# Back-edge hints on the pair loops of a graph network kernel

### What is the reference?

```
for l in range(3):                       # message layers
    m = relu(concat([x[dst], x[src], edge_attr]) @ msg_w[l] + msg_b[l])
    agg = segment_sum(m, dst)
    x = relu(concat([x, agg]) @ upd_w[l] + upd_b[l])
h = layernorm(x0 + x)
e = h
for r in range(2):                       # relational layers
    W = einsum('rb,bio->rio', coef, bases)
    hproj = einsum('ni,rio->rno', e, W)
    e = segment_sum(hproj[etype, src], dst) + e @ wself + bias
out = layernorm(h + e)
```

### Which lines change?

The six loops over pairs are written with a call that takes `hint_back_edge=True`, the framework's hint for the branch that closes a loop, in place of the engine's plain `Fori`. The loop over groups (`eng.Fori(1, NG)`), the inner loops over further windows, the steps, and all loops of GpSimd and SyncE stay as they were. Bounds and bodies are the same.

```
@@ pipeline
             if STEPS:
-                with eng.Fori(0, STEPS) as i:
+                with nc.Fori(0, STEPS, engines=[eng.engine], hint_back_edge=True) as i:
                     pair(i)
                 with eng.Fori(1, NG) as g:
-                    with eng.Fori(g * SEG - SEG + STEPS, g * SEG) as i:
+                    with nc.Fori(g * SEG - SEG + STEPS, g * SEG, engines=[eng.engine], hint_back_edge=True) as i:
                         pair(i)
                     for x, step in enumerate(steps):
...
-            with eng.Fori((NG - 1) * SEG + STEPS if STEPS else 0, PAIRS - 1) as i:
+            with nc.Fori((NG - 1) * SEG + STEPS if STEPS else 0, PAIRS - 1, engines=[eng.engine], hint_back_edge=True) as i:
                 pair(i)
@@ rel_pipeline
             if STEPS:
-                with eng.Fori(1, STEPS + 1) as i:
+                with nc.Fori(1, STEPS + 1, engines=[eng.engine], hint_back_edge=True) as i:
                     pair(i)
                 with eng.Fori(1, NG) as g:
-                    with eng.Fori(g * SEG - SEG + STEPS + 1, g * SEG + 1) as i:
+                    with nc.Fori(g * SEG - SEG + STEPS + 1, g * SEG + 1, engines=[eng.engine], hint_back_edge=True) as i:
                         pair(i)
...
-            with eng.Fori((NG - 1) * SEG + STEPS + 1 if STEPS else 1, PAIRS - 1) as i:
+            with nc.Fori((NG - 1) * SEG + STEPS + 1 if STEPS else 1, PAIRS - 1, engines=[eng.engine], hint_back_edge=True) as i:
                 pair(i)
```

### Where does the old version spend its time?

One profiled execution on the slowest core, in us unless ns is written; L12 is line 12 of the kernel. 1 busy time (PEld: TensorE's weight loads), 2 busy tenths in 40 slices (PEclk: granted clock), 3 DMA queues, 4 the chain that ended last, 5 costly groups with the idle time before them and its releaser, 6 DMA issues.

```text
span 8839.6 us, 217409 instructions
## 1 busy us (share of the span) xinstructions
PE 7545.4 (85%) x68964; PEld 6015.6 (68%) x68965; DVE 6518.1 (74%) x9686; ACT 2916.8 (33%) x3763; POOL 6488.6 (73%) x6855
## 2 busy tenths in 40 slices
PE   6888888878888888888888887888888888888887
PEld 5777777767777776666677765666666666666666
DVE  6776777767766777766677767777888778888887
ACT  3444434444443443444444442111111122222222
POOL 5777777767777776777777775777777767777776
PEclk9999999999999999999999998888899888888888
DMA  4333333323333333333333331222222211111111
GB/s 94 74 72 72 73 73 72 73 67 73 72 72 72 72 74 68 70 75 77 76 77 74 79 79 34 43 43 43 39 38 43 43 38 35 35 35 35 35 34 33
DMA packets 716266, 527.72 MB, mean 60 GB/s; under 512 B 315359, under 2 KB 518212, under 8 KB 715942
## 3 DMA queue, kind: packets, MB, share of 16 engines
q0 software_dynamic: 218880, 224.57, 13.8%
q1 hardware_dynamic: 457576, 268.92, 12.4%
q10 hardware_dynamic: 39648, 32.12, 1.1%
HBM read 490.74 MB, written 32.62 MB: 59 GB/s over the span
## 4 chain that ended last, share of the span: by engine, by line
POOL 42%; PE 27%; issue 20%; DVE 5%; DVEq 2%; DMA 2%; ACT 2%; POOLq 0%; ACTq 0%; SPq 0%
POOL gath L566 42%; PE found L811 15%; PE pre L827 3%; PE sums L802 3%; PE pre L794 2%; DVEq L426 1%; PE x_sums L802 1%; PE step_ps L951 1%; DMA gath<-rel_table,idx 1%; PE pre L864 1%; DVE picked L1040 1%; DVE hot L1060 1%; DVE mask L1033 0%; DMA gath<-msg_table,idx 0%; PE step_ps L893 0%
## 5 line engine op out<-in xcount | busy, mean ns | idle before, releaser
L566 POOL DMA_INDIRECT gath<-msg_table,idx x4104 | 3894.9, 949 | 1409.8 <-issue 1305.7
L811 PE MATMUL found<-b,mask 128*128 128x256 bf16 x38220 | 4449.5, 278 | 455.5 <-DVE picked L1040 411.3
L811 PEld LDWEIGHTS found<-b,mask 128*128 128x128 bf16 x38220 | 3789.4, 102 | 1442.7 <-issue 619.4
L566 POOL DMA_INDIRECT gath<-rel_table,idx x2736 | 2590.9, 947 | 919.1 <-issue 896.4
L1033 DVE TENSOR_TENSOR mask<-col_ps,row 128x1664 bf16<-128x1664 f32 x982 | 1849.2, 1883 | 201.9 <-DMA row<-row_dram 201.3
L802 PEld LDWEIGHTS sums<-m,hot 128*128 128x128 f32 x7840 | 998.4, 199 | 300.6 <-issue 189.7
L1060 DVE TENSOR_TENSOR hot<-col_ps,dst_rel 128x1024 fp32r<-128x1024 f32 x980 | 1190.7, 1215 | 12.8 <-PE sums L802 12.3
L802 PE MATMUL sums<-m,hot 128*128 128x128 f32 x7840 | 1112.4, 287 | 62.8 <-issue 37.2
L827 PE MATMUL pre<-w_e_diag,attr 128*128 (+1 forms) x1176 | 713.5, 691 | 421.2 <-issue 404.3
L616 ACT ACTIVATE apart<-places,minus_place 128x1024 bf16<-128x1024 int16 x588 | 675.3, 1148 | 993.9 <-DMA places<-place_dram 834.3
L749 ACT ACTIVATE pre<-gath 128x512 f32 (+1 forms) x392 | 235.8, 602 | 1879.1 <-SPq L485 1002.1
(11 more groups left out here) (135 smaller groups left out, 4621.8 us busy)
## 6 DMA issues: line engine op xcount, KB each, us to landing
places<-place_dram SPq DMA_DIRECT2D x588, 256.0 KB
gath<-msg_table,idx POOLq DMA_INDIRECT x4104
row<-row_dram SPq DMA_DIRECT2D x982, 64.0 KB
gath<-rel_table,idx POOLq DMA_INDIRECT x2736
attr<-in_edge_attr SPq DMA_DIRECT2D x588, 64.0 KB
rel_table<-rel_buffer ACTq DMA_DIRECT2D x98, 256.0 KB
idx<-in_src SPq DMA_DIRECT2D x588, 4.0 KB
idx<-rel_sb SPq DMA_DIRECT2D x392, 4.0 KB
```

Source lines behind the costliest of these rows:

```text
L566: pool.indirect_dma_start(gath[:, b * TILES + u, :], None, table, bass.IndirectOffsetOnAxis(ap=idx[b][:, u:u + 1], axis=0)).then_inc(S["ga ...
L811: last = nc.tensor.matmul(found[:, 0:wins * D], mask[q][:, i, :], b3[:, k, CANDIDATES * i:CANDIDATES * i + wins, :].rearrange("p w d -> p ...
```

### What were the times without the change?

| | before |
|---|---|
| median of 3 runs | 8840.75 us (8839.05 to 8842.48) |
| profiled execution | 8841.43 us, its span 8839.6 us |
| mean granted TensorE clock | 0.922 |
| TensorE matmul busy | 7545.4 us (85%) |
| VectorE busy | 6518.1 us (74%) |
| GpSimd busy | 6488.6 us (73%) |
| ScalarE busy | 2916.8 us (33%) |
| chain that ended last | POOL 42%, PE 27%, issue 20%, DVE 5% |

### What was expected?

GpSimd's gather issue was taken as the bound. Layer 3 would give 12 us and layer ends perhaps 2, less the hint's instruction: about 5 us net, so 8,836 us, range 8,805 to 8,850.

### Faster or slower?

The edit hardly moved the run time (+0.27%).

The changed kernel takes 8863.6 us (8860.25 to 8869.66, 12 runs) against 8840.7 us for the kernel before in the same runs: 1.0027 times the time, 95% interval 1.0019 to 1.0035, 23 us slower. The range of the prediction ended at 8850.

The account below looks back on a forecast made before the run.

Parts of the forecast that it names:

- GpSimd's issue rate binds layers 1 and 2 and the relational layers: Layers 1, 2 and both relational layers: GpSimd issues gathers at full rate, 272 or 273 per 340 us window.
- The closing branch costs TensorE at most 0.15 us: Loops over pairs, TensorE: the closing branch costs at most about 0.15 us more than plain program order.
- No stall of microseconds at a loop's closing branch: Closing branch of the loops over pairs: no fetch stall of microseconds seen there.
- The hint saves 0.15 us on 80 passes of layer 3, 12 us, and its own instruction falls in slack: Message layer 3: 0.15 us on some 80 pairs, 12 us before the hint's instruction, which costs in slack elsewhere.
- The strongest way to the other side: VectorE or ScalarE branch stalls, about a microsecond per pair: 40 us of waits go, 8,800 us; chance of over 0.2% faster 0.25.

### Why was the prediction wrong?

**The main cause of the loss is TensorE's own path in message layer 3.** That layer's norm and table steps hold TensorE up, it then works off its backlog through nearly the whole hinted loop without waiting for GpSimd, and anything that a pass gains there goes to the end. The hints add 0.15 us to each pass: over 52 measured passes the loops took 816.8 us instead of 808.8 (817.4 in a second trace), the idle time ahead of the first matmul of a pass 0.54 us instead of 0.41. TensorE's own hint is 0.11 us of it; the rest is VectorE's and ScalarE's, which let TensorE wait longer for VectorE's row. The last gather of the message layers started 19.1 of the 23.1 us late that the last gather of all did. With the hint on TensorE alone the kernel lost 12.9 us, with it on VectorE and ScalarE alone 7.2, and with it on all three 22 to 23. The loops are a third of the loss; a comparable part, 4.3 to 8.2 us, lies in the stretches of steps between them, where TensorE ran longer at 1.2 GHz.

Point by point:

- *GpSimd's issue rate binds layers 1 and 2 and the relational layers, and no change to the others will be seen there.* Right within about 6 us (8 in a second pair of traces). 273 gathers in 340 us after, 272 before; the first norm step of layer 3 came 1.9 us later, and the part behind the last norm step grew by 4.1 us.
- *The closing branch costs TensorE at most 0.15 us and shows no fetch stall.* Right as a reading, and the most useful one. The chunk at the head of a pass even had less idle time (0.41 us) than the one in the middle (0.55), which loads its own window bounds just the same and follows no closing branch. The trace before has the branches themselves (shortest/median/longest in ns; TensorE, VectorE, ScalarE):

```profile
L327 PEldq COMPARE_BRANCH  x222: 67/208/221, 135.8 to 5078.2; - x111
L327 DVEq COMPARE_BRANCH  x222: 43/56/80, 134.7 to 5079.8; - x111
L327 ACTq COMPARE_BRANCH  x222: 34/45/50, 132.8 to 5072.2; - x111
```

  The prediction should have concluded that there was nothing to remove. The Trainium skill (Runtime: NRT & Kernel Launch, "Instruction fetch mechanics") says that a taken branch whose target is outside the fetched window stalls, and gives TensorE room for 2,048 instructions; a pass here is some 370 instructions, so by that rule it fits, and the trace agrees: at most 0.22 us for the branch, before any hint.
- *No stall of microseconds at a loop's closing branch.* That holds for the loops over pairs, and the prediction looked at no other. The trace before does have such a stall, at the closing branch of the loop over groups, which the change left without a hint. On TensorE it took 0.21 us in layers 1 and 2, but 3.8 to 4.1 us all five times that it went back in layer 3, whose body holds three unrolled pairs and the steps:

```profile
L326 PEldq COMPARE_BRANCH  x18: 73/215/4148, 354.0 to 5158.3; - x18
```

  It is as long in the changed kernel (3.4 to 3.9 us). The longest lies in an idle stretch of TensorE of 6.8 us. What a hint there would give back no run shows.
- *The hint saves 0.15 us on 80 passes of layer 3, 12 us, and its own instruction falls in slack.* This is the step that failed, in sign. It expected some 5 us less time, and the kernel took 23 more. The size of 12 us was near the share of the hinted passes (52 of the 79 cost 8.0 us), by luck, and it was a cost. The prediction had itself named layer 3 as the place where TensorE holds GpSimd up; slack for the hint's instruction could not be there too. One ordinary instruction in the hint's place on all three engines cost 6.0 us of those 8.0, and the hint on TensorE alone 5.7. So TensorE's part is not the hint's special work but one more instruction where it has already run dry: from the closing branch to the load of the next window bounds 0.40 us became 0.51 with the hint and 0.52 with the ordinary instruction. The other part is the hint's own. With it VectorE's other branches in a pass took 0.125 us instead of 0.056, and with the ordinary instruction 0.056. A second hint on the same branch cost 4.4 us more in the loops.
- *Nothing was forecast for the steps.* Their stretches hold the heads of only two hinted passes each, and yet grew by 8.2 us together (4.3 in a second trace, by 536.1 less 531.8). Most of it lies in the granted clock: TensorE had 30 to 35 us of such a stretch at 1.2 GHz in seven of twelve cases, where before it never had over 27. Its busy time in the six stretches grew by 10.1 us (6.7 in the second pair) for the same work; in the third alone it was 70.6 us against 67.3. Shown is that this comes with the change, but also, more rarely, with the ordinary instruction (one stretch of six); how the shift comes about is open.
- *Nothing was forecast for the exit of a loop.* It costs 0.2 to 0.4 us each, and nearly only where TensorE is hinted: 169.8 us of exits became 172.1, 172.1 with the hint on TensorE alone, but 170.3 with it on the other two and 170.2 with an ordinary instruction. It stands as idle time inside the work right behind the loop, in the kernel with the hint on TensorE alone:

```profile
4581.67 1.06 PE L794 MATMUL pre<-a,hotT 128*128 x24 [0.31 <-issue]
```

and, without TensorE's hint, with none:

```profile
4581.23 0.86 PE L794 MATMUL pre<-a,hotT 128*128 x24
```

  Just ahead of it the first branch behind the loop is slow. At five of the six exits of layer 3 it took 0.95 to 2.3 us in all five traces with TensorE's hint, and 0.33 to 0.36 in the four without. The same line with the hint on TensorE alone, then on the other two alone (ns):

```profile
L830 PEldq COMPARE_BRANCH  x588: 70/218/2083, 96.6 to 5324.6; - x196
```

```profile
L830 PEldq COMPARE_BRANCH  x588: 70/208/372, 96.1 to 5323.2; - x196
```

  That fits a fetch of the loop's head which delays the code behind the loop, but this is argued and not shown: the fetches themselves are not in the trace.
- *The strongest way to the other side was a hidden branch stall of about a microsecond on VectorE or ScalarE.* There is none: in the trace before, the closing branches of the message layers' loops took them at most 0.08 and 0.05 us, and the next instruction began at most 0.27 us after. With the hint on those two alone the kernel was 7.2 us slower, and VectorE's multiplication of the picked rows waited on "issue" for 309.2 us there against 280.9 before, 180 and 181 times.

Not settled: what moves the low clock in the steps, what the fetch has to do with the stall at a loop's exit, and how the 4 us behind layer 3 divide between the two changes of table and the relational loops.

### What carries over to other kernels?

A hint for a loop's closing branch can only give back a stall that is there. Compare the idle time ahead of the first instruction of a pass with that ahead of the same instruction in the middle of an unrolled pass: where the first is no longer, as here (0.41 against 0.55 us), leave the hint out, since it costs an instruction on each pass and some tenths of a microsecond when the loop is left. Look up the branches themselves in the trace, for every loop and not only for the hot one: the pair loops' took 0.2 us at most on TensorE, the group loop's 4 us in one layer. An engine that waits on average is not one with slack everywhere: price each added instruction in the stage where that engine carries the chain. And if one must be added to such a loop, behind a long run of matmuls it cost 0.07 us, at the head of the pass 0.11.

### What did the hardware show that was not expected?

- At the head of a TensorE pass one register move costs 0.115 us of the end of the loop, and TensorE's hint the same, 0.11 us. With the hint on all three engines it is 0.154 us, and a second one adds 0.08 us.
- Where a loop is hinted, the other branches inside it take longer, too: 0.056 us became 0.125 on VectorE, 0.045 became 0.100 on ScalarE, 0.208 became 0.218 on TensorE (medians). With a register move instead they stayed as they were.
- The first branch behind a loop whose closing branch was hinted took 0.95 to 2.3 us on TensorE instead of 0.33 to 0.36, at five exits of six.
- Small changes of timing in front of TensorE's idle stretches changed how long it ran at 1.2 GHz afterwards, by 4 to 8 us in a stretch of 90, in the third, fourth and fifth stretch of both executions of the changed kernel.
- The gather's issue has a median of 944 ns in some executions and 947 in others, on the same chip too. That is 16 us in the time of a program: its kernel's other executions took 8867 to 8871 us where the one with 944 ns took 8853.7.
